# A graph network's propagation self term by tile, its elu as a maximum, its bulk sums in chunks

### What is the reference?

```python
def _L1(x, ...):
    h = jax.nn.elu(_sage_conv(x, src, dst, W1l, b1, W1r, n))
    return _sage_conv(h, src, dst, W2l, b2, W2r, n)

def _L3(x, edge_index):
    ...
    h = x
    for _ in range(16):
        h_neighbors = segment_sum(norm * h[row], col, num_segments=N)   # edges and a loop on every node
        h = 0.9 * h_neighbors + 0.1 * x
    return h
```

### What does the change do?

The self term (`rest`) is one scalar_tensor_tensor per tile (HD times a scalar, plus XD), run by chunk, five chunks ahead of the chunk's `arrive`, instead of a multiply and an add per group with drains behind them; a semaphore s_self tells `arrive` that it is done. The elu is the maximum of (PSUM value plus bias) and (min(exp, 1) minus 1), so ScalarE no longer writes a relu into the buffer TR (which is gone), and the PSUM buffer is free for TensorE when VectorE's elu is done (s_elu) instead of when ScalarE's evacuation is (s_aev). Two sums over 20 tiles, in `affine` and at the end of a pair, become sums by chunk; in `affine` by chunk only where a beat is given. Left out of the diff: the declarations, and `elu_no`, which lists the elu chunks by their number.

```diff
@@ -760,8 +761,7 @@
                 if func is None:
                     if e >= 2:
                         act.wait_ge(s_elu, r0(s_elu, eper, e - 1))
-                    A.activation(TE[0:F, e % 2, 0:cols], src, ACT.Exp, bias=bias(bname))
-                    A.activation(TR[:, e % 2, 0:cols], src, ACT.Relu, bias=bias(bname)).then_inc(s_aev, 1)
+                    A.activation(TE[0:F, e % 2, 0:cols], src, ACT.Exp, bias=bias(bname)).then_inc(s_aev, 1)
                 else:
                     if free is not None:
                         act.wait_ge(s_b, r0(s_b, per, free))
@@ -939,7 +939,9 @@
                     if 1 <= s <= S_CHUNKS:
                         n = s - 1
                         pe.wait_ge(s_tev, n + 1)
-                        if n >= 2:
+                        if n >= 2 and s_chunk(n - 2)[0] == 1:
+                            pe.wait_ge(s_elu, n - 2 - EB * NC + 1)
+                        elif n >= 2:
                             pe.wait_ge(s_aev, n - 1)
                         PE.matmul(PA[n % 2][0:F, 0:CH * P], w(["W1", "WR1", "UA"][s_chunk(n)[0]]),
                                   HT[0:F, n % 3, :], start=True, stop=True).then_inc(s_a, 1)
@@ -979,7 +981,10 @@
                                 n = c.t + q * NC + i - 1
                                 na = c.a + q * NC + i - 1
                                 pe.wait_ge(s_tev, r0(s_tev, per, n + 1))
-                                pe.wait_ge(s_aev, r0(s_aev, per, na - 1))
+                                if 2 * NC <= q * NC + i - 3 < 4 * NC:
+                                    pe.wait_ge(s_elu, r0(s_elu, 2 * NC, c.e + q * NC + i - 3 - 2 * NC + 1))
+                                else:
+                                    pe.wait_ge(s_aev, r0(s_aev, per, na - 1))
                                 for h in range(2):
                                     c0, c1 = h * CH * P // 2, (h + 1) * CH * P // 2
                                     if h == 1:
@@ -1026,7 +1031,10 @@
             def d_a(n, parts, ch):
 
                 cols = n_tiles(ch) * P
-                pe.wait_ge(s_aev, n - 1)
+                if n - 2 in elu_no:
+                    pe.wait_ge(s_elu, c.e + elu_no[n - 2] + 1)
+                else:
+                    pe.wait_ge(s_aev, n - 1)
                 for j, (wt, rhs, tn) in enumerate(parts):
                     pe.wait_ge(s_tev, tn + 1)
                     last = PE.matmul(PA[n % 2][0:F, 0:cols], wt, rhs[:, 0:cols], start=(j == 0),
@@ -1222,7 +1230,7 @@
                     if beat is not None:
                         beat(k + 2)
 
-            def elu(e, u, r0, eper, uper, free, cols=CH * P):
+            def elu(e, u, r0, eper, uper, free, bname="s1", cols=CH * P):
 
                 dve.wait_ge(s_aev, r0(s_aev, uper, u + 1))
                 if free is not None:
@@ -1234,7 +1242,8 @@
                 V.tensor_scalar(TE[0:F, e % 2, 0:cols], TE[0:F, e % 2, 0:cols], 1.0, -1.0, ALU.min, ALU.add)\
                     .then_inc(s_eh, 1)
                 dve.wait_ge(s_eh, r0(s_eh, eper, e + 1))
-                V.tensor_tensor(UT[0:F, u % 3, 0:cols], TE[0:F, e % 2, 0:cols], TR[:, e % 2, 0:cols], ALU.add).then_inc(s_elu, 1)
+                V.scalar_tensor_tensor(out=UT[0:F, u % 3, 0:cols], in0=PA[u % 2][0:F, 0:cols], scalar=bias(bname),
+                                       in1=TE[0:F, e % 2, 0:cols], op0=ALU.add, op1=ALU.max).then_inc(s_elu, 1)
 
             def pb(n, count=CH):
                 return PB[n % 2][0:P, 0:count * F].rearrange("p (k f) -> p k f", k=count)
@@ -1247,7 +1256,8 @@
                     V.tensor_tensor(H[:, k:k + step, :], H[:, k:k + step, :], gb[0][:, k:k + step, :], ALU.mult)
                     if beat is not None:
                         beat(1)
-                V.tensor_tensor(X, X, gb[1][:, 0:size, :], ALU.add)
+                for k in range(0, size, step):
+                    V.tensor_tensor(X[:, k:k + step, :], X[:, k:k + step, :], gb[1][:, k:k + step, :], ALU.add)
                 dve.drain()
                 for k in range(0, size, step):
                     V.tensor_tensor(X[:, k:k + step, :], X[:, k:k + step, :], H[:, k:k + step, :], ALU.add)
@@ -1554,7 +1564,12 @@
                         ln_rest(9, lane, 0, tiles_at(p, PAIR_V - TAIL - 4), tiles_at(p, PAIR_V - TAIL))
                 for lane in range(2):
                     dve.wait_ge(s_norm, r0(s_norm, 10 * NC, c.norm + (8 + lane + 1) * NC))
-                    V.tensor_tensor(LH[lane][:], LX[lane][:], LH[lane][:], ALU.add).then_inc(s_fin, 1)
+                    for i in range(NC):
+                        last = V.tensor_tensor(LH[lane][:, span(i), :], LX[lane][:, span(i), :], LH[lane][:, span(i), :],
+                                               ALU.add)
+                        if i < NC - 1:
+                            sums(tiles_at(p, PAIR_V - TAIL + TAIL * (NC * lane + i + 1) / (2 * NC)))
+                    last.then_inc(s_fin, 1)
                     sums(tiles_at(p, PAIR_V - TAIL + TAIL * (lane + 1) / 2))
 
             source_stage()
@@ -1707,21 +1722,23 @@
             with dve.Fori(0, STEPS // GROUP) as r:
                 summed = 0
 
-                def rest(i, b):
-
-                    n, (t0, t1) = GROUPS[b][1] - GROUPS[b][0], GROUPS[b]
-                    dve.wait_ge(s_tb[b], turn.at(s_tb[0], GROUP * 32, 32 * (5 + i)))
-                    dve.wait_ge(s_hb[b], turn.at(s_tb[0], GROUP * 32, 32 * (5 + i)))
-                    if b == NG - 1:
+                def rest(i, ch):
+
+                    if ch in STARTS:
+                        b = STARTS.index(ch)
+                        dve.wait_ge(s_tb[b], turn.at(s_tb[0], GROUP * 32, 32 * (5 + i)))
+                        dve.wait_ge(s_hb[b], turn.at(s_tb[0], GROUP * 32, 32 * (5 + i)))
+                    if ch == DC:
                         dve.wait_ge(s_tbb, turn.at(s_tbb, GROUP * 16, 16 * (5 + i)))
-                    V.tensor_tensor(group(HD, b), group(HD, b), sized(asc[:, t0:t1], n), ALU.mult)
-                    dve.drain()
-                    V.tensor_tensor(group(HD, b), group(HD, b), group(XD, b), ALU.add)
-                    dve.drain()
+                    for t in tiles(ch):
+                        last = V.scalar_tensor_tensor(out=HD[:, t, :], in0=HD[:, t, :], scalar=asc[:, t:t + 1],
+                                                      in1=XD[:, t, :], op0=ALU.mult, op1=ALU.add)
+                    last.then_inc(s_self, 1)
 
                 def arrive(i, ch):
 
                     n = unit(5 + i, ch)
+                    dve.wait_ge(s_self, turn.at(s_self, GROUP * UN, i * UN + ch + 1))
                     dve.wait_ge(s_seg, turn.at(s_seg, GROUP * UN, n + 1))
                     if ch < DC:
                         V.tensor_tensor(HD[:, span(ch), :], ps(n), HD[:, span(ch), :], ALU.add).then_inc(s_left, 1)
@@ -1734,8 +1751,11 @@
                     nonlocal summed
                     for u in range(summed, n):
                         i, t = u // TICKS, u % TICKS
-                        if t % CH == 0 and t // CH in STARTS:
-                            rest(i, STARTS.index(t // CH))
+                        if t == 0:
+                            for ch in range(NC):
+                                rest(i, ch)
+                        if t % CH == 0 and t // CH + NC < UN:
+                            rest(i, t // CH + NC)
                         if t % CH == CH - 1:
                             arrive(i, t // CH)
                     summed = max(n, summed)
```

More of the change, by code:

```diff
@@ L64, in gnn_kernel @@
         TE = sb("TE", [128, 2, CH * P])
-        TR = sb("TR", [F, 2, CH * P])
         W = sb("W", [128, WCOLS])
@@ L181, in gnn_kernel @@
         s_res = sem("s_res")
+        s_self = sem("s_self")
         s_out = sem("s_out")
@@ L360, in gnn_kernel @@
         no, used_t, used_a, T_N, A_N, B_N = plan()
+        elu_no = {no["s1", "a", ch]: ch for ch in range(UN)}
         NO_SLOT = (None,) * 7
@@ L1671, in _ @@
                     if g == "s1" and a_c is not None:
-                        elu(c.e + a_c, no[g, "a", a_c], const, 0, 0, None, n_tiles(a_c) * P)
+                        elu(c.e + a_c, no[g, "a", a_c], const, 0, 0, None, cols=n_tiles(a_c) * P)
                     if seg_c is not None:
```

### What did one profiled run look like?

One profiled execution on the slowest core, in us unless ns is written; L12 is line 12 of the kernel. 1 busy time (PEld: TensorE's weight loads), 2 busy tenths in 40 slices (PEclk: granted clock), 3 DMA queues, 4 the chain that ended last, 5 costly groups with the idle time before them and its releaser, 6 DMA issues.

```text
span 4697.7 us, 54092 instructions
## 1 busy us (share of the span) xinstructions
PE 2692.0 (57%) x13618; PEld 2275.8 (48%) x13618; DVE 2551.9 (54%) x8816; ACT 1793.6 (38%) x4216; POOL 3287.4 (70%) x2507
## 2 busy tenths in 40 slices
PE   5786255677877365473755837456473764736610
PEld 4564144555755255462644626456363653635500
DVE  5675533533425667465564665646565564656630
ACT  1466553532456542333423334333242433325210
POOL 7777843676664077777777877867877877877867
PEclk9776566687787666665656656566565665657555
DMA  4332421222222132323223232232323213232231
GB/s 105 80 84 52 111 64 47 63 54 52 63 43 54 51 73 53 94 56 83 58 52 85 64 85 53 69 79 53 96 53 85 65 51 85 55 85 61 55 90 28
DMA packets 225494, 315.40 MB, mean 67 GB/s; under 512 B 162993, under 2 KB 177897, under 8 KB 224685
## 3 DMA queue, kind: packets, MB, share of 16 engines
q0 software_dynamic: 153760, 112.63, 11.9%
q1 hardware_dynamic: 65265, 160.86, 11.4%
q10 hardware_dynamic: 6160, 38.40, 3.1%
HBM read 143.70 MB, written 164.60 MB: 66 GB/s over the span
## 4 chain that ended last, share of the span: by engine, by line
POOL 36%; issue 13%; PE 6%; DMA 5%; DVE 4%; ACT 0%; POOLq 0%; DVEq 0%; SPq 0%; ACTq 0%
POOL M L594 34%; DMA M<-tab,sidx 4%; POOL out L617 2%; PE PS L907 2%; PE PA L987 2%; PE PB L926 2%; DVE bst L1216 1%; PE PT L917 1%; DMA tab<-HD 1%; DVE LH L1488 0%; DMA HB<-HD 0%; DVE HD L1719 0%; PE PS L897 0%; DVEq L1718 0%; ACT LH L635 0%
## 5 line engine op out<-in xcount | busy, mean ns | idle before, releaser
L594 POOL DMA_INDIRECT M<-tab,sidx x2000 | 2649.2, 1325 | 1199.4 <-issue 1108.6
L907 PE MATMUL PS<-M,EQ 125*125 125x96 f32 x4200 | 957.1, 369 | 1189.8 <-DMA M<-tab,sidx 1077.0
L907 PEld LDWEIGHTS PS<-M,EQ 125*125 125x125 f32 x4200 | 866.7, 280 | 1335.7 <-issue 1015.7
L635 ACT ACTIVATE LH<-LX,lnv 125x96 f32<-125x96 f32 x1200 | 447.6, 455 | 781.3 <-DVE lnv L1202 781.1
L926 PEld LDWEIGHTS PB<-W,UT 97*125 97x125 f32 x3202 | 550.2, 252 | 132.3 <-issue 98.5
L926 PE MATMUL PB<-W,UT 97*125 97x96 f32 x3202 | 562.5, 335 | 66.7 <-DVE UT L1237 31.1
L1727 DVE TENSOR_TENSOR HD<-PS,HD 125x384 f32<-125x384 f32 x400 | 221.6, 554 | 651.0 <-PE PS L907 649.4
L987 PE MATMUL PA<-HT,W 96*96 96x250 f32 x1200 | 483.3, 508 | 0.0
L917 PE MATMUL PT<-ident,LH 125*96 125x125 f32 x1480 | 325.8, 364 | 239.7 <-ACT LH L635 153.7
L772 ACT ACTIVATE UT<-PA,W 96x500 f32<-96x500 f32 x352 | 236.0, 671 | 484.8 <-PE PA L987 369.1
L917 PEld LDWEIGHTS PT<-ident,LH 125*96 125x96 f32 x1480 | 247.9, 183 | 254.8 <-ACT LH L656 86.2
(11 more groups left out here) (199 smaller groups left out, 4096.6 us busy)
## 6 DMA issues: line engine op xcount, KB each, us to landing
tab<-HD SPq DMA_DIRECT2D x84, 840.0 KB
M<-tab,sidx POOLq DMA_INDIRECT x2000, 3.2
LX<-in_x ACTq DMA_DIRECT2D x20, 840.0 KB
out<-LH ACTq DMA_DIRECT2D x20, 840.0 KB
tab<-LX SPq DMA_DIRECT2D x17, 840.0 KB
tab<-HD SPq DMA_DIRECT2D x21, 672.0 KB
tab<-LH SPq DMA_DIRECT2D x14, 840.0 KB
tab<-HD SPq DMA_DIRECT2D x84, 97.5 KB
```

The lines of the kernel that those rows point to most:

```text
L594: gp.indirect_dma_start(M[:, t % SLOTS, 0:F], None, table, bass.IndirectOffsetOnAxis(sidx[:, t:t + 1], 0)).then_inc(s_g[c % NC], 16)
L635: last = A.activation(H[:, k, :], X[:, k, :], func, bias=lnv[:, slot, 1, k:k + 1], scale=lnv[:, slot, 0, k:k + 1])
L907: last = PE.matmul(PS[unit(rnd, ch) % 2][0:P, k * F:(k + 1) * F], EQ[:, t, :], M[:, t % SLOTS, 0:F], start=True, stop=True)
```

### How fast was the old version?

| what | value |
|---|---|
| time, median of 3 runs | 4690.24 us (4685.05 to 4710.41) |
| the profiled execution's own time / its span | 4699.55 us / 4697.7 us |
| GpSimd (POOL) busy | 3287.4 us, 70% |
| TensorE matmul (PE) busy | 2692.0 us, 57% |
| VectorE (DVE) busy | 2551.9 us, 54% |
| ScalarE (ACT) busy | 1793.6 us, 38% |
| chain that ended last, by engine | POOL 36%, issue 13%, PE 6%, DMA 5%, DVE 4% |
| span of the gathers of the 16 steps | 1649.1 to 4495.3 us |

### What happened to the run time?

Faster: a run takes 2.2% less time than it did.

The changed kernel takes 4591.37 us (median of 4 runs, 4586.8 to 4599.41) against 4696.95 us (4 runs); the ratio is 0.978, its 95% interval 0.9762 to 0.9798. The profiled execution took 4589.28 us, its span is 4587.5 us.

A forecast was written before the change was run, and what follows sets the result against it. The prediction took GpSimd's gather issue to set the propagation's pace, with some 220 us excess. Costs of 157 and 56 us replaced by 30 and 20 remove about 160 us, nearly all on the path: 4,535 us, range 4,470 to 4,635.

The forecast's parts named there:

- GpSimd's issue bounds the stretch: Propagation, 2,847 us: 1,599 gather issues take 2,152.9 us, some 220 us excess; two-SBUF-input VectorE operations hold each until they end.
- The bulk self term: Propagation steps: four multiply-and-add pairs per step, 16 steps, at 2.45 us per pair, cost 157 us of issue excess.
- the bulk sums: Affine and pair end: 40 sums of 2.16 us, at an average of 1.4, cost up to 56 us of excess.
- Per-tile operations: Changed self term: 1,616 operations of 0.23 us on VectorE, each met by chance, cost about 30 us of excess.
- Sums of a fifth of the length: Affine and pair end after the change: the shorter sums by chunk still cost some 20 us of excess.
- The elu counts for nothing: The elu edit was given no gain or loss in the forecast time.
- The way to a slower kernel: Back-to-back per-tile runs hold GpSimd and the PSUM buffer kept until the elu's end stalls TensorE: about 4,720 us; slower 0.04.

### Why was the prediction mostly right, and where its sum failed?

The main cause of the measured 105.6 us (4696.95 to 4591.37): GpSimd's issue of the gathers sets the pace of the 16 propagation steps, each issue is held back by stretches of VectorE operations with two SBUF inputs, and the change cut the most costly of these stretches, the self term's bulk pairs, into runs of four tiles, most of which lie apart. The 1,600 issues took 98.8 us less over their undisturbed 1.209 us (220.3 to 121.5), and the stretch they fill is 100.0 us shorter. At the self term alone this excess fell by 107.0 us (150.7 to 43.7).

- **GpSimd's issue bounds the stretch, and a VectorE bulk operation holds it back until it ends.** Right. With the self term's runs parted by drains as well, the excess fell by 184.5 us in all and the time to 4513 us, 175 under its kernel before: the excess goes to the time nearly one for one.
- **The bulk self term costs 157 us and the bulk sums 56.** Near: 150.7 and 45.9, charged issue by issue. For the 157 that is partly luck: the price of one pair, 2.45 us, was taken for all 64 pairs of twenty tiles, which cost 128.2, and the pairs of the two smaller groups were left out, which cost 22.5.
- **Per-tile operations are met by chance, one at a time, and cost some 30 us.** The size was not far off (43.7 us), but by luck, for the reason was wrong. An issue that came late in a run without a gap was mostly held to the end of the run, past the ends of single operations. With one operation per tile, but by group in runs of 20 as the bulk ones stood, the kernel took 4711.8 us where before took 4693.0, with 159.9 us of excess left there; with the two operations kept, but over four tiles at a time and spread over the step, it took 4580.1. So it was the part of the change to which the prediction gave no price, the spreading by chunk five chunks ahead, that brought the gain, and the operation that it credited brings none by itself.
- **Sums of a fifth of the length cost some 20 us.** This is the term that was most mis-sized: 54.3 us after the change, against 45.9 before it. The five chunks of the affine's add follow each other in 2.42 us without a gap and hold GpSimd no less than the bulk add did: 37.4 against 21.8 us, of which 12.7 are two issues that were held already by the self term's run at a step's start. With drains between these chunks the add's share was 22.1 us and the kernel took 4573 us. The neighbours of that add, not touched, rose from 7.4 to 18.8 us; with the self term's runs parted they were at 7.9. A page of the Trainium skill (SBUF — State Buffer, Summary: rules for kernel authors) says that when VectorE has two SBUF inputs while the GpSimd operation reads SBUF, the second one to issue blocks until the first has finished. For a lone operation the traces agree (an issue of 2.94 us under a bulk multiply, ending 1.08 us after it); but here an issue was held until the last of 34 operations without a gap had ended, and took 7.54 us in all.
- **The elu counts for nothing.** Too low: its last operation now reads PSUM and one SBUF tile, and its excess went from 12.4 us to none. The kernel with self term and elu took 16 us less than the one with the self term alone (4601.3 and 4617.4); the intervals overlap, but the stretch of the gathers is 17.5 us shorter too.
- **Sum.** 157 and 56 less 30 and 20 made about 160 us. Measured: 150.7 and 45.9 less 43.7 and 54.3 are 98.6; the elu's 12.4, the neighbours' -11.4 and -0.8 of others nearly cancel. The time, 4591 us, lies inside the range of 4,470 to 4,635, 56 us above the likeliest value of 4,535.
- **The way to a slower kernel,** about 4,720 us, named two things. Runs back to back do hold GpSimd as a long operation does, and where all runs were long, per tile but by group, the kernel took 4711.8 us. In the changed kernel, of the self term's runs, only the one at a step's start is long: 15 of the 16 held an issue, which costs 54.6 us in all. TensorE's stall on the PSUM buffer did not reach GpSimd: its wait for TensorE in the propagation is 13.4 us (11.9 before).

What stays open: why an issue that comes within about a microsecond of a run's start mostly gets through, when one that comes later is mostly held to the end, and why all issues got through in five of the 64 runs of 20. No run here took that apart.

### What carries over to other kernels?

Where GpSimd's issue sets the pace, look for its longest issues and at what VectorE does until about a microsecond before they end. What counted here was the length of a stretch of operations with two SBUF inputs without a gap, not the length of one: cutting an operation up gained nothing until other work, or a drain, stood between the pieces. In this kernel one drain behind every four tiles was worth more (78 us) than the fused elu and the chunked sums together (26 us).

### What did the runs show that was not expected?

- Short operations in a row act as one. A run of 20 of 0.23 us each held an issue of GpSimd to its end (the issue took 4.75 us), like a bulk operation of 2.15 us (2.94 us).
- A drain, which looks like a cost on VectorE, is cheap: 416 of them raised the self term's busy time from 397.2 to 404.9 us and the idle time ahead of it from 0.9 to 9.5 us, and took 85.7 us from GpSimd's excess.
- A chunk's work can be made slower and the kernel faster: a multiply and an add over four tiles (451.6 us of VectorE in all) in place of the fused operation (397.5) at the same places took 37 us off the kernel.
